# Graph attention: destination rows as the fifth transfer of a tile, copies and waits on ScalarE, the blanks' addend on TensorE

## The diff under test

The destination rows of tile t+1 are issued in GpSimd's tile t, behind its first four gathers, and `own_free` is raised behind VectorE's last read of a tile's destination rows, ahead of the wait for the gathered rows. ScalarE takes two copies from VectorE (the kept destination row and the sums, `num`) and the wait for the gathered rows, which it hands on as `list_ready`; it starts the next tile's copies behind `res_ready`. The addend that blanks the empty picked slots (`lacks`) is stored in bf16, and TensorE adds it into the accumulated rows with one matmul for each group of picked slots, where VectorE had added it to the logits.

```diff
@@ -158,7 +158,7 @@
     g["GIDX"] = s.dram("GIDX", [P, (U + T) * GS], I32)
     g["AIDX"] = s.dram("AIDX", [P, (U + T) * S], I32)
     g["CODES"] = s.dram("CODES", [T, LS * P], BF16)
-    g["LACKS"] = s.dram("LACKS", [P, T * LS])
+    g["LACKS"] = s.dram("LACKS", [P, T * LS], BF16)
     g["H"] = s.sb("H", [P, T, D])
     g["dinv"] = s.sb("dinv", [P, T])
     g["mout"] = s.sb("mout", [P, T])
@@ -593,6 +593,7 @@
         bests_i = s.sb("bests_i", [P, T, LS], I32)
         codes = s.sb("codes", [P, T, LS])
         lacks = s.sb("lacks", [P, T, LS])
+        lacks_b = s.sb("lacks_b", [P, T, LS], BF16)
         code_rows = s.sb("code_rows", [LS, T, P], BF16)
         left_counts = s.sb("left_counts", [P, T])
         most_left = s.sb("most_left", [T, 1])
@@ -632,7 +633,7 @@
                                      g["SLOT"][:, bass.ds(nc.s_assert_within(base + q, 0, U, skip_runtime_bounds_check_because="the tables are sized for it") * (3 * S), 3 * S)]).then_inc(b_in, 16)
                         sp.reg_add(pairs, pairs, 1)
             sp.wait_ge(lists_ready, 1)
-            sp.dma_start(g["LACKS"], lacks[:, :, :].rearrange("p t s -> p (t s)")).then_inc(lists_out, 16)
+            sp.dma_start(g["LACKS"], lacks_b[:, :, :].rearrange("p t s -> p (t s)")).then_inc(lists_out, 16)
             for t in range(T):
                 base = sp.value_load(g["info"][0:1, 3, t:t + 1], min_val=0, max_val=U)
                 second = sp.value_load(g["info"][0:1, 8, t:t + 1], min_val=1, max_val=U + T - 1)
@@ -680,6 +681,7 @@
                 en.after(dve.tensor_scalar(absent[:, :, :], lists[:, :, :], 0.0, float(NO_ROW * LW + 1), ALU.is_equal,
                                            ALU.mult))
                 en.mark(dve.tensor_copy(bests_i[:, :, :], codes[:, :, :]))
+                en.mark(dve.tensor_copy(lacks_b[:, :, :], lacks[:, :, :]))
                 en.after(dve.tensor_tensor(lists[:, :, :], absent[:, :, :], lists[:, :, :], ALU.add))
                 en.mark(dve.tensor_scalar(bests_i[:, :, :], bests_i[:, :, :], int(math.log2(LW)), P - 1,
                                           ALU.logical_shift_right, ALU.bitwise_and))
@@ -1579,7 +1581,7 @@
         own_rest = s.sb("own_rest", [P, wd])
         codes = s.sb("at_codes", [P, LS * P], BF16)
         pick = s.sb("at_pick", [P, 2, LS * P], BF16)
-        lacks = s.sb("at_lacks", [P, T, LS])
+        lacks = s.sb("at_lacks", [P, T, LS], BF16)
         res = s.sb("res", [P, hc])
         arow = s.sb("arow", [P, hc])
         brow = s.sb("gbrow", [P, hc])
@@ -1603,14 +1605,15 @@
         own_free, own_split, pick_ready = s.sem("own_free"), s.sem("own_split"), s.sem("pick_ready")
         z_ready, z_copied = s.sem("z_ready"), s.sem("z_copied")
         ex_ready, ex_done, wgt_ready = s.sem("gex_ready"), s.sem("gex_done"), s.sem("wgt_ready")
-        sum_ready, num_taken = s.sem("sum_ready"), s.sem("num_taken")
+        sum_ready, num_ready = s.sem("sum_ready"), s.sem("num_ready")
+        own_put, list_ready = s.sem("own_put"), s.sem("list_ready")
         res_ready, res_out = s.sem("res_ready"), s.sem("res_out")
         x_idx_in, x_in, x_free = s.sem("x_idx_in"), s.sem("x_in"), s.sem("x_free")
         x_ex_ready, x_ex_done, x_wgt, x_sum = (s.sem(n) for n in ("x_ex_ready", "x_ex_done", "x_wgt", "x_sum"))
         c_steps, own_steps, tile_steps, end_steps, x_steps = (
             s.sem(n) for n in ("gc_steps", "go_steps", "gt_steps", "ge_steps", "gx_steps"))
         block = ctx.enter_context(nc.Block())
-        O_STEPS, T_STEPS, E_STEPS, X_STEPS = 5, 15, 5, 13
+        O_STEPS, T_STEPS, E_STEPS, X_STEPS = 5, 13, 4, 13
 
         def tiles(eng, tile):
 
@@ -1664,7 +1667,7 @@
 
             def store(done, t):
 
-                wait_count(sp, res_ready, done, g["sp_turns"])
+                wait_count(sp, res_ready, done + 1, g["sp_turns"])
                 sp.dma_start(result[bass.ds(t * P, P), :], res[:, :]).then_inc(res_out, 16)
 
             load_list(0, 0)
@@ -1709,9 +1712,8 @@
                     at = bass.IndirectOffsetOnAxis(ap=gx[:, c:c + 1], axis=0)
                     pool.indirect_dma_start(GX[:, c, :], None, left, at).then_inc(x_in, 16)
 
-            for b in range(2):
-                pool.wait_ge(nid_in[b], 16)
-                own_rows(b)
+            pool.wait_ge(nid_in[0], 16)
+            own_rows(0)
 
             def tile(t, b, i, last):
                 halves = list_halves(pool, g, t)
@@ -1724,6 +1726,10 @@
                         pool.indirect_dma_start(G[:, b, c, :], None, left, at).then_inc(g_in[b], 16)
 
                 gather(0)
+                if not last:
+                    wait_count(pool, nid_in[1 - b], 16 * (i + 1 + b), g["pool_turns"])
+                    wait_count(pool, own_free, t + 1, g["pool_turns"])
+                    own_rows(1 - b)
                 for j in range(1, LB // LH):
                     with pool.If(halves > j):
                         gather(j)
@@ -1733,10 +1739,6 @@
                         pool.memset(G[:, b, LH * j:LH * j + LH, hc:wd], -BIG).then_inc(blank[b], 1)
                 extras(pool, prev, nx, gather_extra)
                 pool.reg_mov(prev, extra_of(pool, g, t))
-                if not last:
-                    wait_count(pool, nid_in[b], 16 * (i + 2), g["pool_turns"])
-                    wait_count(pool, own_free, t + 1, g["pool_turns"])
-                    own_rows(b)
             tiles(pool, tile)
             extras(pool, prev, nx, gather_extra)
 
@@ -1754,6 +1756,10 @@
                     for third in range(3):
                         row = own_thirds[:, b, third, :].unsqueeze(1).to_broadcast([P, gw, wd])
                         pe.matmul(out, g["ident_b"][:, :], row, start=(third == 0), stop=False, skip_group_check=True)
+                    lack = lacks[:, bass.ds(t, 1), k * gw:(k + 1) * gw].squeeze(1) if not isinstance(t, int) \
+                        else lacks[:, t, k * gw:(k + 1) * gw]
+                    pe.matmul(out.rearrange("p (k w) -> p k w", w=wd)[:, :, hc:wd], g["ident_b"][:, :],
+                              free_bcast(lack, 0, heads), start=False, stop=False, skip_group_check=True)
                     for c in range(gw):
                         at = k * gw + c
                         for third in range(3):
@@ -1769,6 +1775,7 @@
                     mm = pe.matmul(bank(g, 5)[:, 0:wd], g["ident"][:, :], GX[:, c, :], start=(c == 0), stop=(c == B - 1))
                 mm.then_inc(x_sum, 1)
 
+            pe.wait_ge(consts_in, 48)
             add_picked(0, 0)
 
             def tile(t, b, i, last):
@@ -1777,7 +1784,7 @@
                 if not last:
                     add_picked(t + 1, 1 - b)
                 wait_count(pe, wgt_ready, t + 1, g["pe_turns"])
-                wait_count(pe, num_taken, t + 1, g["pe_turns"])
+                wait_count(pe, num_ready, t + 1, g["pe_turns"])
                 for k in range(NS):
                     mm = pe.matmul(bank(g, 4)[:, 0:wd], g["ident"][:, :], z[:, b, k, :], start=(k == 0),
                                    stop=(k == NS - 1))
@@ -1788,15 +1795,15 @@
         @block.vector
         def _(dve):
             prev, nx = counters(dve, "v", "v_turns")
-            gathered = [dve.alloc_register(f"v_gathered{b}_{s.id}") for b in range(2)]
             for b in range(2):
-                dve.reg_mov(gathered[b], 0)
                 dve.sem_inc(g_free[b], 1)
                 dve.sem_inc(gi_free[b], 1)
                 dve.sem_inc(sum_ready, 1)
-            dve.sem_inc(num_taken, 1)
+            dve.sem_inc(num_ready, 1)
             for _ in range(ZB):
                 dve.sem_inc(z_copied, 1)
+            dve.sem_inc(own_free, 1)
+            dve.sem_inc(res_ready, 1)
             dve.sem_inc(res_out, 17)
             dve.sem_inc(end_steps, E_STEPS)
             dve.sem_inc(x_free, 1)
@@ -1858,9 +1865,7 @@
             def finish(done, b):
 
                 se = Steps(dve, end_steps, done * E_STEPS)
-                wait_count(dve, sum_ready, done + 2, g["v_turns"])
-                se.after(dve.tensor_copy(num[:, :], bank(g, 4)[:, 0:wd]))
-                dve.sem_inc(num_taken, 1)
+                wait_count(dve, num_ready, done + 1, g["v_turns"])
                 extras(dve, prev, nx, weigh_extra(b))
                 se.after(dve.reciprocal(rd[:, :], num[:, hc:wd]))
                 wait_count(dve, res_out, done * 16 + 1, g["v_turns"])
@@ -1874,7 +1879,6 @@
 
             def tile(t, b, i, last):
                 st = Steps(dve, tile_steps, t * T_STEPS)
-                halves = list_halves(dve, g, t)
                 if not last:
                     next_own(t + 1, 1 - b, i + b)
                 zb, Gb, rows = z[:, b], G[:, b], own[:, b]
@@ -1887,20 +1891,16 @@
 
                 if last:
                     wait_count(dve, own_in[b], i * 16 + 16, g["v_turns"])
-                st.mark(dve.tensor_copy(own_kept[:, b, :], rows[:, 1, :]))
+                wait_count(dve, own_put, t + 1, g["v_turns"])
```

(38 more changed lines are left out.)

## What the kernel has to compute

```python
def _gatv2_conv(x, src, dst, Wl, bl, Wr, br, att, bias, Hh, Cc):
    s, d = _add_self_loops(src, dst)
    xl = (x @ Wl + bl).reshape(N, Hh, Cc)
    xr = (x @ Wr + br).reshape(N, Hh, Cc)
    e = jax.nn.leaky_relu(xl[s] + xr[d], NEG_SLOPE)
    logits = jnp.einsum('ehc,hc->eh', e, att)
    m = jax.ops.segment_max(logits, d, num_segments=N)
    a = jnp.exp(logits - m[d])
    denom = jax.ops.segment_sum(a, d, num_segments=N)
    a = a / (denom[d] + 1e-16)
    out = jax.ops.segment_sum(xl[s] * a[:, :, None], d, num_segments=N)
    return out.reshape(N, Hh * Cc) + bias

def _L0_gnn_ref(features, edge_index, ...):
    x = _ssg_conv(features, src, dst, W_ssg, b_ssg)
    x = _gatv2_conv(x, src, dst, W1l, b1l, W1r, b1r, att1, bias1, 12, 12)
    x = _gatv2_conv(x, src, dst, W2l, b2l, W2r, b2r, att2, bias2, 1, 64)
    return x

x = x + _L0_gnn_ref(relu(layernorm(x)), ...)   # then three other layers in the same manner
```

## The kernel as it stood

| what | value |
|---|---|
| time, median of 3 | 6198.65 us (6197.7 to 6203.76) |
| the profiled execution's own time | 6204.75 us |
| its span | 6202.9 us |
| VectorE busy | 3131.3 us (50%) |
| GpSimd busy | 3144.0 us (51%) |
| TensorE busy, matmuls | 2063.9 us (33%) |
| VectorE busy between 2900 and 3100 us, in the first attention | 175.46 of 200 us |
| ScalarE busy | 818.4 us (13%) |
| gathers of both attentions (L1724) | 1000, 969.4 us busy, idle 317.5 us before them |
| destination rows (L1702) | 52, 49.4 us busy, idle 659.8 us before them |

### One profiled run, no edit

One profiled execution on the slowest core, in us unless ns is written; L12 is line 12 of the kernel. 1 busy time (PEld: TensorE's weight loads), 2 busy tenths in 40 slices (PEclk: granted clock), 3 DMA queues, 4 the chain that ended last, 5 costly groups with the idle time before them and its releaser, 6 DMA issues. The chain is left out here.

```text
span 6202.9 us, 78929 instructions
## 1 busy us (share of the span) xinstructions
PE 2063.9 (33%) x17719; PEld 1749.2 (28%) x17720; DVE 3131.3 (50%) x5322; ACT 818.4 (13%) x1147; POOL 3144.0 (51%) x3337
## 2 busy tenths in 40 slices
PE   2001122110000535666664366887577100000001
PEld 1001122110000425555553366777562000000000
DVE  9315777775534457888883344555444222222221
ACT  0201122211058101111110000000014000000000
POOL 0364765667730046555441665654100477777774
PEclk9999999999955667888885565666789555555555
DMA  9320000000059434333221232232229322222221
GB/s 411 131 28 14 6 6 5 5 5 3 3 196 325 171 75 69 74 70 68 60 50 28 48 46 43 50 48 56 115 101 398 63 47 56 55 54 48 52 48 36
DMA packets 360096, 490.94 MB, mean 79 GB/s; under 512 B 242335, under 2 KB 266144, under 8 KB 360016
## 3 DMA queue, kind: packets, MB, share of 16 engines
q0 software_dynamic: 118144, 135.58, 13.9%
q1 hardware_dynamic: 225072, 271.66, 13.0%
q10 hardware_dynamic: 16800, 82.74, 3.2%
HBM read 367.28 MB, written 122.44 MB: 79 GB/s over the span
## 5 line engine op out<-in xcount | busy, mean ns | idle before, releaser
L1724 POOL DMA_INDIRECT gathered<-TAB,gat_idx x1000 | 969.4, 969 | 317.5 <-issue 313.3
L880 POOL DMA_INDIRECT PAIR<-pair,pair_at x876 | 864.6, 987 | 395.8 <-issue 395.8
L2212 POOL DMA_INDIRECT e_rows<-FEATURES,e_idx x876 | 842.5, 962 | 275.8 <-issue 266.7
L1782 PE MATMUL banks<-at_z,ident 128*128 128x156 f32 (+1 forms) x4900 | 826.1, 348 | 246.5 <-DVEq L1918 246.5
L1782 PEld LDWEIGHTS banks<-at_z,ident 128*128 128x128 f32 x4900 | 817.1, 251 | 253.2 <-issue 253.2
L2320 DVE TENSOR_TENSOR e_z<-e_rows,e_attr 128x512 f32 x116 | 80.5, 694 | 927.3 <-DMA e_rows<-FEATURES,e_idx 859.3
L808 PE MATMUL banks<-differs,ident_b 128*128 128x32 bf16 (+6 forms) x3642 | 191.9, 221 | 805.4 <-DVEq L752 805.4
L2391 PE MATMUL banks<-ident,oxt 128*64 128x128 f32 x25 | 6.8, 417 | 1326.3 <-ACT oxt L2379 1326.3
L808 PEld LDWEIGHTS banks<-differs,ident_b 128*128 128x128 bf16 x3642 | 183.5, 119 | 811.0 <-issue 811.0
L1702 POOL DMA_INDIRECT own<-TAB,nidc x52 | 49.4, 951 | 659.8 <-DVEq L1903 400.1
L2391 PEld LDWEIGHTS banks<-ident,oxt 128*64 128x64 f32 x25 | 3.3, 157 | 1327.6 <-issue 1326.5
(11 more groups left out here) (412 smaller groups left out, 4388.1 us busy)
## 6 DMA issues: line engine op xcount, KB each, us to landing
PAIR<-fill ACTq DMA_DIRECT2D x25, 3200.0 KB, 34.7
rows<-PAIR SPq DMA_DIRECT2D x100, 800.0 KB
prow<-PAIR SPq DMA_DIRECT2D x25, 3200.0 KB
at_codes<-CODES SPq DMA_DIRECT2D x50, 768.0 KB
KEPT<-A SPq DMA_DIRECT2D x25, 800.0 KB, 14.6
A<-KEPT SPq DMA_DIRECT2D x25, 800.0 KB, 22.0
gathered<-TAB,gat_idx POOLq DMA_INDIRECT x1000
PAIR<-pair,pair_at POOLq DMA_INDIRECT x876, 2.1
```

What stands on the lines that cost most here:

```text
L880: pool.indirect_dma_start(g["PAIR"], at, pair[:, k, c, :], None, bounds_check=OFF - 1, oob_is_err=False).then_inc(rest_out if j else first ...
L1724: pool.indirect_dma_start(G[:, b, c, :], None, left, at).then_inc(g_in[b], 16)
L1782: mm = pe.matmul(bank(g, 4)[:, 0:wd], g["ident"][:, :], z[:, b, k, :], start=(k == 0), stop=(k == NS - 1))
L2212: pool.indirect_dma_start(G[:, k, c, :], None, table, at).then_inc(g_in[q], 16)
```

## On the chip

Faster: a run takes 2.5% less time than it did.

The kernel after takes 6047.83 us (6046.99 to 6049.76, 4 runs) against 6201.2 us for the kernel before in the same comparison: a ratio of 0.9754, 95% interval 0.9739 to 0.9769, about 153 us less. The profiled execution took 6046.99 us, its span is 6045.2 us.

The account below looks back on a forecast made before the run. The prediction took a ring between GpSimd and VectorE to bound the second attention and VectorE the first. Gains of 58, 30 and 45 us sum to 133 us, giving 6066 us, range 6010 to 6115 us.

Parts of the forecast that it names:

- The ring of the second attention: Second attention: GpSimd and VectorE wait on each other, 38.85 us per full tile; cutting this leaves 32.5 us.
- The second attention's sum: Second attention: 58 us from full tiles plus 30 us from the rest, 88 us gained.
- nine full tiles: Second attention, tiles with 24 gathers: some 6.4 us less each, 58 us over nine.
- the other fifteen tiles: Second attention, tiles with 20 gathers or fewer: 2 us less each, 30 us in all.
- a ring of 29 us through TensorE and ScalarE: Second attention, 20 gathers or fewer: TensorE's sums, 21.14 us, then copy, exponentials, previous tile's end and weighting, 8 us.
- The first attention: 45 us forecast: First attention: VectorE is the bound and loses copies, addend, waits and register work, 1.8 us per tile over 25 tiles.
- The way to the other side: Both attentions: ScalarE's added work lengthens TensorE's ring 4 us per second-attention tile and stretches the first; about 6215 us.

## Afterwards

### Why the prediction was right, and where it was off

**The main cause.** The kernel became faster because GpSimd no longer waits, before it fetches the destination rows and the next tile's gathers, until VectorE has added the gathered rows of the tile before. With only the order and the release of the destination rows changed in the kernel before, the time fell from 6210.19 to 6087.62 us; with all the rest of the change and this part undone it was 6177.48 us. So the destination rows are worth some 123 us by themselves, and the work and the waits taken off VectorE 33 to 44 us (6210.19 to 6177.48 without the new rows; 6087.62 to 6043.92 with the rows released early). With the new rows in place, the relief of VectorE acts in the first attention: it went from 1003.2 to 962.1 us there, the second from 731.7 to 728.2.

**The ring of the second attention: right.** A ring is a closed chain of steps that wait for each other, and its length is the time of a tile. The prediction read one of 38.85 us through the addition of the gathered rows, the destination rows, 24 gathers and their landing, and expected 32.5 us without it, GpSimd's own 25 issues and a little. The five full tiles without an extra block took 31.6 to 32.5 us, and the trace shows GpSimd issuing there at 0.30 us behind the last issue with no other wait. What opens the ring is the release of the buffer behind VectorE's last read of it: with the early release and the old place in GpSimd's order the kernel took 6043.92 us, as fast as the whole change. The new place with the old release does not open it but takes four gathers, 5 us, out of it: 6080.39 us, with 1.5 to 3 us of the wait left in the tiles that GpSimd bounds.

**The second attention's sum: 88 us forecast, 104 measured; two terms mis-sized.** The prediction gave 58 us to nine full tiles (24 gathers). They gained 36 us: five of them 6.8 us each and one 4.2, but the three that share GpSimd with extra blocks of eight gathers gained 0.2 us or lost up to 1.1. With one block, 33 issues of 1.25 us make about 41 us, and such tiles took 41.7 and 42.9 us before and 42.8 and 42.7 after; GpSimd had no wait of 0.4 us or more in them before the change, so it was their bound already. The prediction gave the other fifteen tiles 2 us each, 30 us in all, and they gained 68. It took TensorE's sums at 21.14 us for each tile, and with them a ring of 29 us through TensorE and ScalarE. That ring is there, and it was sized well where the clock is low: a tile at the end took 28.2 us, 21.35 of them from the first sum to ScalarE's copy of them. But in the kernel after, in the tiles with 20 gathers, every second tile's sums run at the high level of TensorE's clock. From the first sum of a tile to that of the next it is 28.4 us where the sums run at the low level, and 23.2 to 25.5 us where they run at the high one. The timeline of TensorE, and the windows of the same two stretches (busy us of PE, weight loads, VectorE, ScalarE and GpSimd with their counts, then granted clock, DMA share, GB/s):

```profile
3918.98 21.14 PE L1789 MATMUL banks<-at_z,ident 128*128 128x65 f32 x98 [9.90 <-DVEq L1918]
...
3947.35 11.13 PE L1789 MATMUL banks<-at_z,ident 128*128 128x65 f32 x98 [0.55 <-DVEq L1918]
```

```profile
3918.98:3940.10 21.12, 21.12 (x99) 21.08 (x100) 12.13 (x16) 0.00 (x0) 16.30 (x19) 0.50 0.45 53
3947.35:3958.50 11.15, 11.15 (x100) 11.08 (x101) 7.55 (x11) 0.06 (x1) 8.86 (x13) 1.00 0.48 76
```

The same 98 matmuls took 21.14 us at a granted clock of 0.50 (1.2 GHz), after TensorE had been idle for 9.90 us, and 11.13 us at 1.00 (2.4 GHz), after 0.55 us of idle time. Before the change the sums of the tiles with 20 gathers took 21.14 us in every tile, behind 5.2 to 7.5 us of idle time. Both lengths stood in the trace of the kernel before; the second of these lines is from its tiles with 16 gathers:

```profile
3920.00 21.14 PE L1782 MATMUL banks<-at_z,ident 128*128 128x65 f32 x98 [5.53 <-DVEq L1918]
...
4116.50 11.13 PE L1782 MATMUL banks<-at_z,ident 128*128 128x65 f32 x98 [1.08 <-DVEq L1918]
```

So the tiles with 20 gathers came down to GpSimd's 21 issues, 26.3 us, and a little: 187.5 us for seven, 26.8 each, where the forecast gave them 2 us off 33.3. The Trainium skill (TensorE: Matmul & The Clock Gate, section "What's actually happening") says that the clock knows two settings only, half rate and full; the trace agrees, with 0.50 and 1.00 in these stretches.

**The first attention: 45 us forecast, 59 measured; one step missing.** The prediction took VectorE as the bound of all its tiles and gave each 1.8 us for what leaves VectorE. In the tiles with 20 gathers that is what came, 39.0 to 37.2 us. The trace shows the parts, each from an end to the next start on VectorE, by turns in the two tiles of the loop body: from the end of the subtraction of the maximum to the reciprocal 1.2 or 1.3 us became 0.6 or 0.8 (the copy of the sums), from the logits to the addition 0.7 became 0.27 (the addend), and the gap at the head of a tile went from 1.5 or 1.1 us to 0.8 or 0.4. The change takes the load of the tile's count of gathers off VectorE there; that this load filled the gap is argued and not shown by a run. The copy of the kept row gave nothing: the stretch that held it, from the split of the destination row to the next logits, took 0.88 us before and 0.96 after. What the prediction left out is that the tiles with 24 gathers were in GpSimd's ring here too. In the kernel before, VectorE waited for the gathered rows and GpSimd for the addition behind them:

```profile
2552.90 4.05 DVE L1901 TENSOR_TENSOR at_z<-gathered,banks 128x3744 f32<-128x3744 f32 x1 [2.22 <-DMA gathered<-TAB,gat_idx]
...
2557.92 0.94 POOL L1702 DMA_INDIRECT own<-TAB,nidc  x1 [9.38 <-DVEq L1903]
```

The last five of these tiles took 41.4 us each before, 41.4 with the rest of the change but the old destination rows, and 37.6 after. That part is worth 19 us, of which the forecast had 9.

**The way to the other side did not come about.** The prediction named it: ScalarE, which now ends the copy of the sums and waits for the tile before, would stretch the ring through TensorE by 4 us per tile. With the new destination rows, the second attention took 731.7 us without this work on ScalarE and 728.2 us with it. With the old destination rows it did grow, from 832.1 to 841.3 us: about 0.4 us per tile, a tenth of the 4 us. It went mostly into the ring of the gathers: from the end of the last gather's issue to the addition it was 4.3 to 5.1 us in the full tiles with the landing handed on by ScalarE, 3.9 to 4.75 before.

Luck has a share in how near the sum came. The term of the full tiles was 22 us too large, those of the other tiles and of the first attention 38 and 14 us too small, so that part of the error cancelled: the two attentions gained 163 us where 133 were forecast, and the time of the whole kernel fell by 153.

### What to carry to other kernels

Ask of each buffer when its last reader is done, and release it there and not with the group that happens to be released next: an in-order engine that waits for one small buffer holds back all transfers behind it, here for 7.4 us in a full tile of the second attention. When two rings are close, take the length of the second from a stretch in which it is the bound, and ask whether its clock or its waits will still be the same once the first is gone. Sort tiles by what bounds each before multiplying a gain by their number: here the same edit gave 6.8, 6.5, 1.8 and about 0 us per tile.

### What the runs showed that was not expected

VectorE's comparison that builds the 0/1 matrices takes 1.02 us, but 1.81 us when GpSimd's memsets of blanks fall on it, as in this tile of the kernel before (timeline, first attention):

```profile
3016.38 0.59 POOL L1732 MEMSET gathered<- 128x576 f32 x1
3016.64 1.81 DVE L1812 TENSOR_SCALAR at_pick<-at_codes,pcol 128x3072 bf16<-128x3072 bf16 x1 [1.52 <-issue]
```

Five comparisons of the first attention met memsets there, in a sixth tile a cast of VectorE did (1.52 us in place of 0.24), and the tiles with 16 gathers took 39.3 to 40.6 us against 38.9 to 39.1 us for those with 20. In the kernel after GpSimd runs ahead, none of them meets a memset in the first attention, and both kinds take 37.2 us. The Trainium skill (SBUF — State Buffer, section "Who interferes with whom") names this form of VectorE instruction among those that can take a port shared with GpSimd, so that one blocks the other; the stretched comparison agrees with it. The cost is small, and it was not isolated by a run of its own.
